# Expert gates of a mixture-of-experts layer: spread by DRAM broadcasts instead of a selection matmul

## Chip, cores and metric

One Trainium2 chip, all 8 cores, one image (3136 tokens of 64 channels) on each; the cores exchange nothing. The metric is the device time of the slowest core, in microseconds (us).

## What is computed

The network is a similarity convolution, a conformer block (two FFNs, attention, a convolution of 31 taps) and, last, a layer of 16 experts. The change is in the last one, of which the reference is:

```python
logits = jnp.einsum('bsd,de->bse', x, gate_w) + gate_b
probs = jax.nn.softmax(logits, axis=-1)
top_probs, top_idx = jax.lax.top_k(probs, 2)
top_probs = top_probs / jnp.sum(top_probs, axis=-1, keepdims=True)
dispatch = jnp.sum(jax.nn.one_hot(top_idx, n_experts) * top_probs[..., None], axis=-2)
h1 = jnp.einsum('bsd,edh->bseh', x, w1)
h2 = jnp.einsum('bsd,edh->bseh', x, w2)
hidden = jax.nn.silu(h1) * h2
expert_out = jnp.einsum('bseh,eho->bseo', hidden, w3)
return jnp.einsum('bseo,bse->bso', expert_out, dispatch)
```

All 16 experts are computed for every token, and the result of each is multiplied by its gate (`dispatch`, of which 14 of 16 are zero) and summed. t is the layer's input after the block, x its layer norm.

## The kernel before

The last block of the program (from line 1111) does the experts. Tokens stand along the free axis, in 7 chunks (NQC) of QC = 448 tokens, each chunk 4 tiles of TOK = 112 tokens. An outer loop runs over the chunks and an inner one over the 16 experts (`pe_experts`, line 1203 on). The order of every engine's instructions is written out by hand; semaphores alone tie the engines.

For expert e, TensorE makes h1 and h2 by six float16 matmuls of 64 rows (line 1216: high part of the weights by high and low part of x, low part of the weights by high part of x). w1 and its input lie on partitions 0 to 63, w2 and its input on 64 to 127, so a matmul of h1 and one of h2 can run side by side. The results go to one of 3 slots (banks 0 to 5 of PSUM). ScalarE applies Silu (line 1266), VectorE multiplies by h2 into HB (line 1297). Experts go in pairs q = 0 to 7. `pe_pair` (line 1136, four records in the trace for its two float32 matmuls) multiplies the hidden values of both experts by w3 into bank 6, the even expert's result on partitions 0 to 63 and the odd one's on 64 to 127; it comes after the matmuls of expert 2q + 3, so the pair of experts 14 and 15 falls into the next chunk, at its expert 1.

The gates must stand the same way: the even expert's gate of each token on 64 partitions, the odd one's on the other 64. `pe_spread` (line 1172) makes that by one float16 matmul of a selection matrix `sel16` with DPT (the gates, turned, as high and low part) into bank 7, at every even expert; `act_spread` (line 1243) copies bank 7 to DB, and `dve_scale` (line 1286) multiplies bank 6 by DB into OF (pair 0) or TM (others). GpSimd adds TM to OF (line 1310). At expert 3 of the next chunk `pe_finish` (line 1183) folds the two halves of OF and turns them to token rows in bank 7, VectorE adds them to the token sum in OUT (line 1291), and SyncE stores the chunk (line 1591).

Gates come by a route of VectorE stages (`route`, lines 1428 to 1476): group 0 is chunk 0, done ahead; group 1 is the other 24 tiles, in chunk 0 between the experts (REST_AFTER). The last stage, "operands", adds the two weighted one-hots to DP (line 1470), casts the high part to DPX (line 1474) and subtracts the low part (line 1476). `pe_turn` (line 1156) turns 4 tiles of DPX for chunk i + 1 at expert 13 of chunk i into bank 7 (four float16 matmuls with the identity), and `act_turn` (line 1161) copies them to DPT. In chunk 0, `pe_tokens` (line 1195) turns token tiles in bank 7 as well (float32 transposes). Bank 7 is thus shared by spread, turn, tokens and finish, and each of them waits until the one before has been read.

KB, 128 partitions of 25 KB, holds keys in the attention and is free in this block, as are the heads 2 and 3 of QB but for DPT.

Of the kernel before, what the change touches and what calls it, by code (L numbers as in the profile page):

```python
# [21 lines left out]
TOK = 112  # L22
# [54 lines left out]
def build(nc, x, tables, trig, iota, sel, params, dw, w_conv, w_f1u, w_f1d, w_f2u, w_f2d,  # L77
          wqk, wv, wo, w_pw1, w_pw2, w_gate, b_gate, w_e1, w_e2, w_e3, out):
    with ExitStack() as ctx:
# [67 lines left out]
        SWAPS = [slice(CH * c + 2 * PAD if c else 0, CH * (c + 1) + 2 * PAD) for c in range(NCH)]  # L147
        SWAP_PARTS = [c + 1 for c in range(NCH)]
        kbf = KB[:, :, :].rearrange("p h t -> p (h t)").bitcast(F32)
        stage = kbf[:, 0:EXPERTS * HID].rearrange("p (e n) -> p e n", e=EXPERTS)  # L150
        stage3 = kbf[:, 2 * EXPERTS * HID:2 * EXPERTS * HID + EXPERTS // 2 * 128].rearrange("p (q n) -> p q n", n=128)
        HI4 = [Z2[:, :].bitcast(F16), G[:, :].bitcast(F16)]
# [20 lines left out]
        def isem(name):  # L173
            return sem(name)
# [30 lines left out]
        dp_zeroed, dp_turned, dp_copied, spread_ready, spread_copied = [  # L205
            isem(n) for n in ("dp_zeroed", "dp_turned", "dp_copied", "spread_ready", "spread_copied")]
        shift_added, out_added = isem("shift_added"), isem("out_added")

# [900 lines left out]
        with nc.Block() as block:  # L1111
# [26 lines left out]

            def spread_at(i, e, first):

                if e % 2 or (first and e == 0):
                    return None
                return (i - 1, PAIRS - 1) if e == 0 else (i, (e - 2) // 2)

# [6 lines left out]
            def pe_turn(pe, c):  # L1153

                for t in range(TC):
                    mm = pe.matmul(ps[:, 7, TOK * t:TOK * (t + 1)], DPX[:, TC * c + t, :], ident16[0:TOK, 0:TOK], start=True, stop=True)
                mm.then_inc(dp_turned, 1)

            def act_turn(act, c):
                act.wait_ge(dp_turned, c + 1)  # L1160
                act.activation(DPT[:, QC * c:QC * (c + 1)], ps[:, 7, 0:QC], ACT.Copy).then_inc(dp_copied, 1)

            def pe_spread(pe, i, q):

                pe.wait_ge(dp_copied, min(i + 1 + (2 * q + 2 > TURN_AT), NQC))
                if i == 0 and 2 * q + 2 > TOKENS_AFTER[0]:

                    pe.wait_ge(tok_copied, sum(e < 2 * q + 2 for e in TOKENS_AFTER))
                pe.wait_ge(spread_copied, i * PAIRS + (q + 1))
                if q == 1:  # L1170
                    pe.wait_ge(fin_added, i + 1)
                pe.matmul(ps[:, 7, 0:QC], sel16[0:C, q, :], DPT[0:C, ds(i * QC, QC)], start=True, stop=True).then_inc(spread_ready, 1)  # L1172

            def pe_finish(pe, i, last=False):

                pe.wait_ge(sum_done, i * (PAIRS - 1) + (PAIRS - 1 + 2 - last))
                pe.wait_ge(spread_copied, i * PAIRS + (PAIRS + 1 + (not last)))
                if last:
                    pe.wait_ge(scaled_ready, i * PAIRS + PAIRS + 2)
                for t in range(TC):  # L1180
                    terms = [OF] + [TM[:, (PAIRS - 1) % 2, :]] * last
                    for k, term in enumerate(terms):
                        mm = pe.matmul(ps[0:TOK, 7, C * t:C * (t + 1)], term[:, TOK * t:TOK * (t + 1)], tb("fold")[:, 0:C],  # L1183
                                       start=(k == 0), stop=(k == len(terms) - 1))
                mm.then_inc(fin_ready, 1)
# [18 lines left out]
            def pe_experts(pe, i, first):  # L1204
                for e in range(EXPERTS):

                    pe.wait_ge(hid_ready, i * EXPERTS + e + 1)
                    s = hidden_slot(i, e)
                    if first and e == 2:

                        pe.wait_ge(lo_ready, 4 * NCH - 2)
                    terms = ((e_hi, 0), (e_hi, 1), (e_lo, 0))
                    for n, (w, part) in enumerate(terms):
                        for k in range(2):
                            rows = slice(C * k, C * (k + 1))
                            mm = pe.matmul(ps[:, 2 * s + k, 0:QC], w[rows, e, :], XHL[rows, part, ds(i * QC, QC)],  # L1216
                                           start=(n == 0), stop=(n == len(terms) - 1))
                    mm.then_inc(h_ready, 1)
                    if e == 2 and first:


                        pe.wait_ge(lo_ready, 4 * NCH)
                        pe_gates(pe, 1)
                        pe.wait_ge(route_step[0], 14)
                        pe_turn(pe, 0)
                    if spread_at(i, e, first):
                        pe_spread(pe, *spread_at(i, e, first))
                    if pair_at(i, e, first):
                        pe_pair(pe, *pair_at(i, e, first))
                    if e == 3 and not first:  # L1230
                        pe_finish(pe, i - 1)
                    if first and e in TOKENS_AFTER:
                        pe_tokens(pe, TOKENS_AFTER.index(e))
                    if e == TURN_AT and i + 1 < NQC:
                        if first:
                            pe.wait_ge(route_step[1], 14)
                        pe.wait_ge(spread_copied, i * PAIRS + (e - 1) // 2 + 1)
                        pe_turn(pe, i + 1)

            def act_spread(act, i, q):  # L1240
# [37 lines left out]

            def dve_scale(dve, i, q):
                dve.wait_ge(eo_ready, i * PAIRS + (EO_SLOTS + q + 1))  # L1280
                dve.wait_ge(spread_copied, i * PAIRS + (q + 2))
                if q == 0:
                    dve.wait_ge(fin_ready, i + 1)
                else:
                    dve.wait_ge(sum_done, i * (PAIRS - 1) + max(q, 2))
                dve.tensor_tensor(TM[:, q % 2, :] if q else OF, DB[:, q % 2, :], ps[:, 6, 0:QC], ALU.mult).then_inc(scaled_ready, 1)  # L1286

            def dve_finish(dve, i):
                dve.wait_ge(fin_ready, i + 2)
# [23 lines left out]
            def _(pe):  # L1313
# [67 lines left out]
                pe_experts(pe, 0, True)  # L1381
                for i in range(1, NQC):
                    pe_experts(pe, i, False)
                pe_spread(pe, NQC - 1, PAIRS - 1)
                pe_pair(pe, NQC - 1, PAIRS - 1)
                pe_finish(pe, NQC - 1, last=True)

            @block.scalar
            def _(act):
                act.preload_act_table_set(LN_EXP)  # L1390

                def inverse(u):
                    act.wait_ge(den_ready, u + 1)
                    if u >= NCH:
                        act.wait_ge(on_ready, u - NCH + 1)
                act_power(act, 0, inverse, lden_ready, rden_ready, lambda u: ps[:, u % 4, 0:CH], SQ, 0.0, -1.0, 2 * NCH)
                act_norm_pair(act, LN_CONV, "cb_conv")
                for c in range(NCH):
                    act.wait_ge(glu_ready, c + 1)
                    act.activation(SQ[:, hcol(c)], ps[:, 4 + c, 0:CH], ACT.Sigmoid, bias=pc("pw1_bg")).then_inc(sig_ready, 1)  # L1400

                act.wait_ge(halo_ready, 4)
                act.wait_ge(ci_ready, NCH)
                for cols in SWAPS:
                    for row in range(2):
                        act.activation(CX[C * row:C * (row + 1), cols], CI[C * (1 - row):C * (2 - row), cols], ACT.Copy).then_inc(swap_ready, 1)
                for c in range(NCH):
                    act.wait_ge(conv_ready, c + 1)
                    act.activation(Z[:, hcol(c)], G[:, hcol(c)], ACT.Silu, bias=pc("bn_bias"), scale=pc("bn_scale")).then_inc(act_ready, 1)
                act.preload_act_table_set(LN_EXP)  # L1410
                act_norm_pair(act, LN_FFN2, "cb_ffn2")
                act_ffn(act, 1, "f2_b1")
                act.preload_act_table_set(LN_EXP)
                act_norm_pair(act, LN_OUT)
                for u, (c, h) in enumerate(DUPS):
                    act.wait_ge(dup_ready, 2 * NCH + u + 1)
                    act.activation(XHL[:, 0, HALF * h + CH * c:HALF * h + CH * (c + 1)], ps[:, 4 + u % 4, 0:CH], ACT.Copy).then_inc(hi_ready, 1)
                act.preload_act_table(ACT.Silu)
                act_tanh(act, 0)

                act_experts(act, 0, True)
                for i in range(1, NQC):
                    act_experts(act, i, False)
                act_spread(act, NQC - 1, PAIRS - 1)

            @block.vector
            def _(dve):
                def route(group, stage):
# [39 lines left out]
                    else:  # L1468
                        dve.wait_ge(done, 11)
                        dve.tensor_tensor(DP[:, g, :], DP[:, g, :], OH[:, g, :], ALU.add).then_inc(done, 1)  # L1470
                        dve.wait_ge(done, 12)

                        dve.wait_ge(dp_zeroed, 1)
# [110 lines left out]
            @block.sync  # L1584
            def _(sp):

                for i in range(NQC):

                    sp.wait_ge(fin_added, i + 2)
                    tiles = slice(TC * i, TC * (i + 1))  # L1590
                    sp.dma_start(out.rearrange("(n p) c -> p n c", p=TOK)[:, tiles], OUT[:, tiles, :]).then_inc(stored, 16)
# [123 lines left out]
```

## Time and profile before

| | us |
|---|---|
| median of 3 runs (lowest, highest) | 965.31 (963.63, 1032.08) |
| the profiled execution, device time | 966.75 |
| its span, first to last instruction, slowest core (core 7) | 965.0 |
| spans of the 8 cores | 956.7 to 965.0 |
| the experts' block in it, from about | 806.9 |
| one chunk, finish to finish | 20.15 |

How to read it: one execution was taken by the hardware profiler. The page gives busy time by engine, and the chain of work that ended last. The timeline lists instructions by start; "x4" are four records merged, with the time from the first one's start to the last one's end. Ends of TensorE's matmuls are modelled and overlap, so what an instruction costs TensorE is the distance from its start to the next start. A name is the program's allocation, not the view: PR holds SL, HB, DB, TM and OF; QB holds DPX and DPT; V holds OUT, DP and OH. Where a bracket stands behind a row, it is the idle time before it and who ended it.

### The profile page before, as it was taken

The page shows a single profiled execution, that of the slowest core. Times are in us where ns is not written, and L with a number is a line of the kernel's source. Part 1 is how long each engine was busy: PE and PEld are TensorE (multiplying, and loading weights), DVE is VectorE, ACT ScalarE, POOL GpSimd, SP SyncE. Part 2 cuts the span into 40 slices and gives each one's busy share as a digit, 9 for nine tenths or more (in the row PEclk, how much of TensorE's full clock was granted, in tenths as well). Part 3 has the DMA queues.
Part 4 walks back from the last instruction along what each step waited for, and adds up shares of the span by engine and source line. Part 5 has one row for each costly group of instructions (what it writes and reads, how often), then busy time and mean ns, then how long its engine had stood idle before and what let it go on. Part 6 is the DMA issues. An engine that isn't in the chain of part 4 may idle for free. (4 is left out here: it accounts for less than half of the span.)

```text
span 965.0 us, 19593 instructions; the slowest of 8 cores (956.7 to 965.0 us)
## 1 busy us (share of the span) xinstructions
PE 884.9 (92%) x7992; PEld 331.6 (34%) x7992; DVE 700.4 (73%) x997; ACT 647.9 (67%) x1266; POOL 147.9 (15%) x136
## 2 busy tenths in 40 slices
PE   4999999889898999999989989999898997899998
PEld 3543443334333332222222222223244443333333
DVE  3678776467799998988989879920159648877775
ACT  3655655874356768888888878899863476565654
POOL 0599100017000000000000000000100001343433
PEclk9999999999699999999999999999999999999999
DMA  8000000006100000000000000000000000000000
GB/s 209 2 1 1 2 1 1 0 1 169 33 2 2 2 2 1 1 2 1 2 2 1 2 1 1 2 2 1 2 0 1 1 1 1 5 6 6 6 6 11
DMA packets 11290, 11.92 MB, mean 12 GB/s; under 512 B 8288, under 2 KB 9120, under 8 KB 11040
## 3 DMA queue, kind: packets, MB, share of 16 engines
q1 hardware_dynamic: 10400, 8.41, 3.6%
q0 software_dynamic: 512, 1.61, 0.6%
q8 instruction: 63, 1.03, 0.4%
q10 hardware_dynamic: 288, 0.66, 0.2%
q14 instruction: 27, 0.22, 0.1%
HBM read 5.05 MB, written 0.80 MB: 6 GB/s over the span
## 5 line engine op out<-in xcount | busy, mean ns | idle before, releaser
L1060 ACT ACTIVATE PR<-ps 128x512 f32<-128x512 f32 (+2 forms) x700 | 334.3, 638 | 96.0 <-PE ps L1022 93.1
L742 DVE TENSOR_REDUCE pmx<-ps 128x2 f32<-128x896 f32 x343 | 356.3, 1087 | 47.6 <-PE ps L730 44.8
L1022 PE MATMUL ps<-QB,KB 98*32 98x512 f16 (+2 forms) x2800 | 204.1, 363 | 14.0 <-ACT QB L775 7.2
L992 PE MATMUL ps<-PR,V 128*32 128x512 f32 (+2 forms) x1400 | 167.4, 553 | 1.1 <-ACT PR L1060 1.1
L453 DVE TENSOR_TENSOR PR<-PR 128x784 f32<-128x784 f32 x100 | 97.9, 1032 | 33.7 <-ACT PR L533 33.7
L1022 PEld LDWEIGHTS ps<-QB,KB 98*32 98x32 f16 x2800 | 62.6, 95 | 159.8 <-ACT PR L1060 103.1
L533 ACT ACTIVATE PR<-ps 128x784 f32<-128x784 f32 x100 | 76.0, 827 | 53.8 <-PE ps L408 53.2
L730 PE MATMUL ps<-G,hall 64*128 64x448 f16 x560 | 93.2, 363 | 11.0 <-DVE pmx L742 10.9
L1266 ACT ACTIVATE PR<-ps 128x448 f32<-128x448 f32 x112 | 61.2, 549 | 49.1 <-PE ps L1216 48.1
L1297 DVE TENSOR_TENSOR PR<-PR,ps 128x448 f32<-128x448 f32 x112 | 69.3, 621 | 31.5 <-ACT PR L1266 31.5
L427 PE MATMUL ps<-PR,V 128*64 128x392 f32 x400 | 73.5, 501 | 1.9 <-DVE PR L453 1.9
L1576 POOL TENSOR_SCALAR X<-X,par 128x392 f32<-128x392 f32 x4 | 5.1, 1286 | 455.7 <-POOLq L965 455.7
L1216 PE MATMUL ps<-XHL,e_hi 64*128 64x448 f16 x448 | 71.2, 352 | 0.4 <-DVE V L1439 0.4
L1310 POOL TENSOR_TENSOR PR<-PR 128x448 f32<-128x448 f32 x48 | 54.5, 1136 | 98.7 <-DVE PR L1286 98.7
L730 PEld LDWEIGHTS ps<-G,hall 64*128 64x128 f16 x560 | 24.9, 93 | 114.8 <-DVE pmx L742 56.2
L1136 PE MATMUL ps<-PR,e 128*64 128x448 f32 x224 | 54.5, 564 | 5.1 <-DVE PR L1286 5.1
L408 PE MATMUL ps<-XHL 64*128 64x392 f16 x600 | 57.6, 327 | 1.0 <-PEq L245 0.9
L1216 PE MATMUL ps<-XHL,e_lo 64*128 64x448 f16 x224 | 49.3, 349 | 0.0
L1074 DVE COPY XHL<-ps 128x512 f32<-128x512 f32 (+2 forms) x7 | 4.3, 621 | 58.8 <-PE ps L992 58.8
L992 PEld LDWEIGHTS ps<-PR,V 128*32 128x32 f32 x1400 | 35.7, 111 | 28.7 <-ACT PR L1060 13.1
L573 PE MATMUL ps<-QB,tab 128*128 128x392 f32 x80 | 35.1, 520 | 4.6 <-DVE QB L609 2.6
L408 PEld LDWEIGHTS ps<-XHL 64*128 64x128 f16 x600 | 26.1, 94 | 36.4 <-issue 20.6
(222 smaller groups left out, 902.8 us busy)
## 6 DMA issues: line engine op xcount, KB each, us to landing
KB<-in_w_e SPq DMA_DIRECT2D x2, 512.0 KB, 8.6
QB<-Z SPq DMA_DIRECT2D x8, 112.0 KB, 2.6
KB<-G SPq DMA_DIRECT2D x8, 112.0 KB, 3.3
xt<-in_x SPq DMA_DIRECT2D x2, 392.0 KB, 7.0
out<-V SPq DMA_DIRECT2D x7, 112.0 KB, 2.0
QB<-Z SPq DMA_DIRECT2D x8, 84.0 KB, 2.8
KB<-G SPq DMA_DIRECT2D x8, 84.0 KB, 2.6
tab<-in_tables ACTq DMA_DIRECT2D x1, 576.0 KB, 4.3
```

The source lines that it names most:

```text
L408: mm = pe.matmul(ps[:, 2 * s + h, 0:CH], XHL[rows, key_part, key0(j):key0(j) + 128], XHL[rows, part, ds(i * CH + HALF * h, CH)], start=(t ...
L427: mm = pe.matmul(ps[64 * h:64 * h + 64, 6 + i % 2, 0:CH], T0[:, k, :], SM[:, n % NSM, CH * h:CH * (h + 1)], start=(k == 0), stop=(k == KT ...
L453: dve.tensor_tensor(SM[:, n % NSM, :], r, r, ALU.mult).then_inc(simsq_ready, 1)
L533: act.activation(RL[:, n % RELU_SLOTS, :].rearrange("p (h n) -> p h n", h=2), ps[:, 2 * s:2 * s + 2, 0:CH], ACT.Relu).then_inc(relu_ready, 1)
L730: mm = pe.matmul(ps[:, bank + e, 0:QC], q, k, start=True, stop=True)
L742: dve.tensor_reduce(pmx[:, 2 * n:2 * n + 2, kc:kc + 1], ps[:, 3 + 2 * (g % 2):5 + 2 * (g % 2), 0:QC], AX.X, ALU.max).then_inc(max_read[g % ...
L992: mm = pe.matmul(ps[32 * h:32 * h + 32, 7, 0:w], V[:, k, 32 * h:32 * h + 32], PR[:, k % PV_SLOTS, h, 0:w], start=(k == 0), stop=(k == KT - 1))
L1022: mm = pe.matmul(ps[KEY_TILE * q:KEY_TILE * (q + 1), score_bank(i, n), 0:AWIDTHS[i]], KB[0:MROW + 2, h, keys], QB[0:MROW + 2, h, chunk(i)] ...
L1060: act.activation(PR[:, j % PV_SLOTS, h, 0:AWIDTHS[i]], ps[:, score_bank(i, n), 0:AWIDTHS[i]], ACT.Exp).then_inc(exp_ready, 1)
L1216: mm = pe.matmul(ps[:, 2 * s + k, 0:QC], w[rows, e, :], XHL[rows, part, ds(i * QC, QC)], start=(n == 0), stop=(n == len(terms) - 1))
L1266: act.activation(SL[:, e % NH, :], ps[:, 2 * hidden_slot(i, e), 0:QC], ACT.Silu).then_inc(gsilu_ready, 1)
L1297: dve.tensor_tensor(HB[:, e % NH, :], SL[:, e % NH, :], ps[:, 2 * hidden_slot(i, e) + 1, 0:QC], ALU.mult).then_inc(hid_ready, 1)
```

## The change

From chunk 1 on no spread matmul and no copy of one are made. The turn of chunks 1 to 6 transposes DP itself, in float32, into 16 partitions of bank 7 (four transposes), and ScalarE copies them to GT (16 partitions, in QB). The stage "operands" of group 1 ends after the addition, so the cast and the subtraction of lines 1474 and 1476 stay for chunk 0 only. SyncE stores the chunk's 16 rows of 448 gates to a DRAM tensor (28 KB), waits until they have landed, and issues 16 transfers: each reads one expert's row and writes it to 64 partitions (64 rows of 1792 bytes, 112 KB), two to each slot of a ring of 14 in KB. `dve_scale` reads that slot and waits for its semaphore in place of `spread_copied`. Chunk 0 keeps the old way. The transfers for chunk i + 2 are issued ahead of the store of the output of chunk i. The finish waits for `fin_added` itself, the second spread's wait for it having gone.

```diff
+        GATE_SLOTS = 14
+        GB = kbf[:, 0:GATE_SLOTS * QC].rearrange("p (a n) -> p a n", a=GATE_SLOTS)
+        GT = QB[0:EXPERTS, 2:4, :].rearrange("p h t -> p (h t)").bitcast(F32)
+        gate_rows = nc.dram_tensor("gate_rows", [EXPERTS, T], F32, kind="Internal").ap()
...
-                if e % 2 or (first and e == 0):
+                if e % 2 or (first and e == 0) or i > 1 or (i == 1 and e):
                     return None
...
+            def broadcast_of(i, q):
+                n = PAIRS * (i - 1) + q
+                return n % GATE_SLOTS, n // GATE_SLOTS
...
                 for t in range(TC):
-                    mm = pe.matmul(ps[:, 7, TOK * t:TOK * (t + 1)], DPX[:, TC * c + t, :], ident16[0:TOK, 0:TOK], start=True, stop=True)
+                    if c:
+                        mm = pe.transpose(ps[0:EXPERTS, 7, TOK * t:TOK * (t + 1)], DP[:, TC * c + t, :], tab[0:TOK, TAB["ident"], 0:TOK])
+                    else:
+                        mm = pe.matmul(ps[:, 7, TOK * t:TOK * (t + 1)], DPX[:, t, :], ident16[0:TOK, 0:TOK], start=True, stop=True)
...
-                if q == 1:
-                    pe.wait_ge(fin_added, i + 1)
...
-                pe.wait_ge(spread_copied, i * PAIRS + (PAIRS + 1 + (not last)))
+                if i == 0:
+                    pe.wait_ge(spread_copied, PAIRS + 1)
+                elif not last:
+                    pe.wait_ge(dp_copied, i + 2)
+                pe.wait_ge(fin_added, i + 1)
...
-                dve.wait_ge(spread_copied, i * PAIRS + (q + 2))
+                if i:
+                    slot, turn = broadcast_of(i, q)
+                    dve.wait_ge(gate_landed[slot], 32 * (turn + 1))
+                    gates = GB[:, slot, :]
+                else:
+                    dve.wait_ge(spread_copied, q + 2)
+                    gates = DB[:, q % 2, :]
...
+                        if group:
+                            return
                         dve.wait_ge(done, 12)
...
+                def spread_gates(c):
+                    cols = slice(QC * c, QC * (c + 1))
+                    sp.wait_ge(dp_copied, c + 1)
+                    sp.dma_start(gate_rows[:, cols], GT[:, cols]).then_inc(rows_stored, 16)
+                    sp.wait_ge(rows_stored, 16 * c)
+                    for q in range(PAIRS):
+                        slot, turn = broadcast_of(c, q)
+                        if turn:
+                            sp.wait_ge(scaled_ready, 2 + PAIRS * c + q - GATE_SLOTS + 1)
+                        for k in range(2):
+                            sp.dma_start(GB[C * k:C * (k + 1), slot, :], gate_rows[2 * q + k:2 * q + k + 1, cols].broadcast_to([C, QC])).then_inc(gate_landed[slot], 16)
+                spread_gates(1)
                 for i in range(NQC):
+                    if i + 2 < NQC:
+                        spread_gates(i + 2)
                     sp.wait_ge(fin_added, i + 2)
```

## Rows read from the trace of the kernel before

**Rows 1.** The page: busy time by engine, and the chain by engine.
```profile
PE 884.9 (92%) x7992; PEld 331.6 (34%) x7992; DVE 700.4 (73%) x997; ACT 647.9 (67%) x1266; POOL 147.9 (15%) x136
...
PE 22%; DVE 3%; ACT 2%; issue 1%; POOL 0%; DVEq 0%; POOLq 0%
```

**Rows 2.** Stretch by stretch, core 7: the chunk from finish to finish (us, busy).
```profile
880.95:901.10 20.15, 20.15 (x148) 7.32 (x148) 14.59 (x26) 11.92 (x25) 7.95 (x7) 1.00 0.03 7
```

**Rows 3.** Groups of instructions, 720 to 966 us: busy us, mean ns.
```profile
L1243 ACT ACTIVATE PR<-ps 128x448 f32<-128x448 f32 x56 | 30.3, 541 | 1.0 <-PE ps L1172 1.0
...
L1172 PE MATMUL ps<-QB,sel 64*128 64x448 f16 x56 | 19.6, 350 | 0.8 <-ACT QB L1161 0.6
```

**Rows 4.** Timeline of TensorE, one pair's round: start, us.
```profile
883.39 0.97 PE L1136 MATMUL ps<-PR,e 128*64 128x448 f32 x4
884.30 0.55 PE L1216 MATMUL ps<-XHL,e_hi 64*128 64x448 f16 x4
...
884.88 0.35 PE L1172 MATMUL ps<-QB,sel 64*128 64x448 f16 x1
...
885.72 0.97 PE L1136 MATMUL ps<-PR,e 128*64 128x448 f32 x4
```

**Rows 5.** Timeline of TensorE, the round with the turn.
```profile
893.62 0.37 PE L1156 MATMUL ps<-ident,QB 112*128 112x112 f16 x4
893.92 0.55 PE L1216 MATMUL ps<-XHL,e_hi 64*128 64x448 f16 x4
...
894.62 0.36 PE L1172 MATMUL ps<-QB,sel 64*128 64x448 f16 x1
...
895.48 0.97 PE L1136 MATMUL ps<-PR,e 128*64 128x448 f32 x4
```

**Rows 6.** Timeline of all engines, around the finish of a chunk.
```profile
877.64 0.97 PE L1136 MATMUL ps<-PR,e 128*64 128x448 f32 x4
...
879.75 1.14 POOL L1310 TENSOR_TENSOR PR<-PR 128x448 f32<-128x448 f32 x1 [1.31 <-DVE PR L1286]
...
879.97 0.97 PE L1136 MATMUL ps<-PR,e 128*64 128x448 f32 x4
...
880.94 1.00 PE L1183 MATMUL ps<-tab,PR 128*112 128x64 f32 x8
```

**Rows 7.** Timeline of TensorE: expert 4, behind the finish.
```profile
881.87 0.55 PE L1216 MATMUL ps<-XHL,e_hi 64*128 64x448 f16 x4
```

**Rows 8.** Timeline of VectorE: the scalings (line 1286) of pairs 0 and 1.
```profile
882.32 0.61 DVE L1286 TENSOR_TENSOR PR<-PR,ps 128x448 f32<-128x448 f32 x1
...
884.65 0.61 DVE L1286 TENSOR_TENSOR PR<-PR,ps 128x448 f32<-128x448 f32 x1
```

**Rows 9.** Timeline of VectorE in the first chunk: the last routing stage.
```profile
830.05 0.36 DVE L1474 CAST QB<-V 112x384 f16<-112x384 f32 x1
830.45 0.56 DVE L1476 TENSOR_TENSOR QB<-V,QB 112x384 f16<-112x384 f32 x1
```

**Rows 10.** Timeline of TensorE in the first chunk.
```profile
821.38 0.65 PE L1195 MATMUL ps<-tab,X 128*112 128x128 f32 x4
...
832.21 0.97 PE L1136 MATMUL ps<-PR,e 128*64 128x448 f32 x4 [0.97 <-DVE PR L1286]
```

**Rows 11.** The transfers of line 938: issue ns min/median/max, and landing.
```profile
L938 SPq DMA_DIRECT2D QB<-Z x16: 564/576/1592, 222.8 to 241.9; - x16
...
DMA to landing us min/median/max: 2.1/3.2/5.2
```

**Rows 12.** The transfers of line 1591: landing.
```profile
DMA to landing us min/median/max: 2.0/2.0/2.1
```

**Rows 13.** DMA queues, 220 to 250 us.
```profile
q1 hardware_dynamic: 1536, 3.21, 41.0%
```

**Rows 14.** Groups of instructions, 224 to 246 us, beside the transfers: busy us, mean ns.
```profile
L742 DVE TENSOR_REDUCE pmx<-ps 128x2 f32<-128x896 f32 x18 | 18.6, 1086 | 2.0 <-PE ps L735 1.2 <-PE ps L730 0.6
```

**Rows 15.** The page: the same group over the whole span.
```profile
L742 DVE TENSOR_REDUCE pmx<-ps 128x2 f32<-128x896 f32 x343 | 356.3, 1087 | 47.6 <-PE ps L730 44.8
```

More of the change, by code:

```diff
@@ L207, in build @@
         shift_added, out_added = isem("shift_added"), isem("out_added")
+        rows_stored, gate_landed = isem("rows_stored"), [isem(f"gate_landed_{k}") for k in range(GATE_SLOTS)]
         SIM_SLOTS, RELU_SLOTS, SQ_SLOTS = 3, 5, NSM
@@ L1160, in act_turn @@
                 act.wait_ge(dp_turned, c + 1)
-                act.activation(DPT[:, QC * c:QC * (c + 1)], ps[:, 7, 0:QC], ACT.Copy).then_inc(dp_copied, 1)
+                if c:
+                    act.activation(GT[:, QC * c:QC * (c + 1)], ps[0:EXPERTS, 7, 0:QC], ACT.Copy).then_inc(dp_copied, 1)
+                else:
+                    act.activation(DPT[:, 0:QC], ps[:, 7, 0:QC], ACT.Copy).then_inc(dp_copied, 1)
             def pe_spread(pe, i, q):
-                pe.wait_ge(dp_copied, min(i + 1 + (2 * q + 2 > TURN_AT), NQC))
-                if i == 0 and 2 * q + 2 > TOKENS_AFTER[0]:
+                pe.wait_ge(dp_copied, 1 + (2 * q + 2 > TURN_AT))
+                if 2 * q + 2 > TOKENS_AFTER[0]:
                     pe.wait_ge(tok_copied, sum(e < 2 * q + 2 for e in TOKENS_AFTER))
                 pe.wait_ge(spread_copied, i * PAIRS + (q + 1))
-                if q == 1:
-                    pe.wait_ge(fin_added, i + 1)
                 pe.matmul(ps[:, 7, 0:QC], sel16[0:C, q, :], DPT[0:C, ds(i * QC, QC)], start=True, stop=True).then_inc(spread_ready, 1)
@@ L1235, in pe_experts @@
                         if first:
-                            pe.wait_ge(route_step[1], 14)
-                        pe.wait_ge(spread_copied, i * PAIRS + (e - 1) // 2 + 1)
+                            pe.wait_ge(route_step[1], 12)
+                            pe.wait_ge(spread_copied, (e - 1) // 2 + 1)
+                        else:
+                            pe.wait_ge(fin_added, i + 1)
                         pe_turn(pe, i + 1)
@@ L1280, in dve_scale @@
                 dve.wait_ge(eo_ready, i * PAIRS + (EO_SLOTS + q + 1))
-                dve.wait_ge(spread_copied, i * PAIRS + (q + 2))
+                if i:
+                    slot, turn = broadcast_of(i, q)
+                    dve.wait_ge(gate_landed[slot], 32 * (turn + 1))
+                    gates = GB[:, slot, :]
+                else:
+                    dve.wait_ge(spread_copied, q + 2)
+                    gates = DB[:, q % 2, :]
                 if q == 0:
@@ L1285, in dve_scale @@
                     dve.wait_ge(sum_done, i * (PAIRS - 1) + max(q, 2))
-                dve.tensor_tensor(TM[:, q % 2, :] if q else OF, DB[:, q % 2, :], ps[:, 6, 0:QC], ALU.mult).then_inc(scaled_ready, 1)
+                dve.tensor_tensor(TM[:, q % 2, :] if q else OF, gates, ps[:, 6, 0:QC], ALU.mult).then_inc(scaled_ready, 1)
             def dve_finish(dve, i):
@@ L1383, in _ @@
                     pe_experts(pe, i, False)
-                pe_spread(pe, NQC - 1, PAIRS - 1)
                 pe_pair(pe, NQC - 1, PAIRS - 1)
@@ L1423, in _ @@
                     act_experts(act, i, False)
-                act_spread(act, NQC - 1, PAIRS - 1)
             @block.vector
```

## The prediction

> **What bounds the kernel now.** I read the page first: TensorE is busy 92% of the span, and the chain that ended last lies on it far more than on any other engine [rows 1]. That share mixes stages, so I cut the experts' block into its chunks. From one finish to the next a chunk takes 20.15 us, TensorE is busy in all of it at a granted clock of 1.00 (its 2.4 GHz level), VectorE in 14.59, ScalarE in 11.92, GpSimd in 7.95 [rows 2]. What TensorE issues sets the end here, unless a loop through the other engines is nearly as long. The timeline shows the round of a pair: the w3 matmuls start at 883.39, the first expert at 884.30, the spread at 884.88, and the next w3 matmuls at 885.72, so a round is 0.91 + 0.58 + 0.84 = 2.33 us [rows 4]. Eight rounds are 18.64; the finish adds 0.93 (880.94 to 881.87 [rows 6, 7]), the turn 0.30 (893.62 to 893.92 [rows 5]), and about 0.3 is waiting.
>
> **Removed: 48 spreads.** The profile has 56 of them, and as many copies of 541 ns on ScalarE [rows 3]; chunk 0 keeps 8. A record's 350 ns is latency, not cost. An expert has six matmuls of the same shape, three on either half of the rows, and takes 0.58 [rows 4], so one stream is 0.19. A spread lies on the lower half alone. Expert plus spread takes 0.84 against 0.58 for an expert, a difference of 0.26, part of which can be the passage to the full-width w3 matmuls. So a removed spread gives 0.19 at its stream, at most 0.26, and 0 if the round is held otherwise. What could hold it is the loop w3, scaling, w3: the scaling of 884.65 ends at 885.26, 0.46 before TensorE asks [rows 8, 4]. That slack is more than 0.26, and VectorE has 5.5 us to spare in a chunk, so I take 0.19. The last spread stands in the tail, where TensorE waits for VectorE anyway; 47 x 0.19 = 8.9 us. The removed ScalarE copies are worth nothing by themselves: TensorE is the busy engine.
>
> **Waits that go.** In the turn's round, from 893.62 to 895.48, 1.86 us pass; 0.30 is the turn and 1.42 an ordinary remainder (884.30 to 885.72), so 0.14 is the spread waiting until ScalarE has emptied bank 7 [rows 5, 4]. It goes in chunks 1 to 5: 0.7. After the finish, 880.94 to 883.39 is 2.45 against 0.93 + 1.42 = 2.35: the spread waits 0.10 for bank 7 to be added [rows 6, 7, 4]. Six times: 0.6.
>
> **Chunk 0.** The cast and subtraction of group 1 go. From the start of the one to the end of the other VectorE spends 0.96 us, and TensorE stands 0.97 waiting for VectorE right behind them [rows 9, 10]. Overlapping starts make it 0.9 gained. At either end: 0 if ScalarE's Silu is next late, 0.97 if all of the stall goes.
>
> **Added on TensorE: float32 turns.** Four float32 transposes of 128 columns take 0.65 from first start to last end [rows 10], the four float16 ones 0.37 [rows 5]; the new ones have 112 columns and 16 weights. Between nothing and 0.28 more each time; by the price of the finish's float32 matmuls (8 of 64 columns in 0.93, so 448 columns in 0.81) up to 0.51 more. I take 0.15, the nearest row being the transposes: 6 x 0.15 = 0.9 lost.
>
> **The wait that takes their place.** The finish needs GpSimd's last addition. It ends at 879.75 + 1.14 = 880.89, and the finish starts at 880.94, 3.30 after the last pair's matmuls at 877.64; the pair between took 0.97, not 0.91, so TensorE already waited 0.06 [rows 6, 4]. With a round of 2.14 TensorE gets there after 2.14 + 0.91 = 3.05, while VectorE and GpSimd need the same 3.30. The stall grows to 0.25, by 0.19; at 6 finishes 1.1 lost. Between 0 (if the missing copy lets the Silu ahead of it come sooner) and 0.25 more.
>
> **Added: transfers.** Per chunk one store and 16 broadcasts on SyncE, which is otherwise idle but for the output's store. That store of chunk i is queued behind the gates of chunk i + 2; its data are ready at expert 3 of the next chunk and the gates at expert 13, so it goes some 11 us later than now. Nobody waits for it: for the last two chunks no gates stand ahead. Rows for the new transfers: 112 KB over 32 partitions of the attention's keys took 576 ns to issue and 3.2 us to land, 5.2 at most [rows 11]; the output's store landed in 2.0 [rows 12]. So 16 x 0.58 = 9.3 us of issuing, plus the wait for the store of 2.0, in a chunk of 18.6. The engines: 1536 packets kept 16 of them 41% of 30 us, 0.13 us each [rows 13]; a broadcast has 64, so 4 per engine, 0.5 us. Both fit, at about half.
> Is the first gate in time? Now the scaling of pair 0 comes 20.15 + 882.32 - 893.62 = 8.85 us after the turn's start [rows 8, 5]. With three spreads (0.57) and a wait (0.14) less, a turn 0.15 and a stall 0.19 longer, the need is at 8.5. The gates: turn 0.45, copy 0.65 with its semaphores, store 2.1, two issues 1.2, landing 3.2: 7.6 with a margin of 0.9. Later pairs are served every 1.2 us and used every 2.14, so only the first can be late. While it waits on VectorE, the hidden products of the next experts stand behind it, and TensorE runs out of slots. At a landing of 5.2 it is 1.1 late. The ring of 14 never holds the SyncE: a slot taken again was scaled six pairs before. VectorE reading beside transfers costs nothing: its reduction took 1086 ns beside the attention's transfers [rows 14] and 1087 on the mean [rows 15].
> The Trainium skill, "DMA: Bandwidth & Descriptors", section "Rules for kernel authors", speaks against this form: two transfers to disjoint halves of the partitions serialize, and one of 128 partitions is wanted. Here that would cost only engine time, of which the rows show half to be free, and no run yet shows a broadcast of one row to 128 partitions.
>
> **Sum.** Gains 8.9 + 0.7 + 0.6 + 0.9 = 11.1; losses 0.9 + 1.1 = 2.0; net 9.1 us. The profiled execution's 966.75 becomes 957.65. It lies 1.44 above the median of the runs, 965.31; taken from that, 956.2 us.
>
> **Rivals.**
> A, the spread gives its whole 0.26: 47 x 0.07 = 3.3 more, 952.9. For it: the 0.84 in the timeline. Against: one stream is 0.19, and the slack of the scaling loop falls to 0.2.
> B, a round shrinks by half of that (0.10), because TensorE then meets VectorE's products: 4.5 less, 960.7. For it: VectorE and ScalarE are chained within each round. Against: VectorE is busy 14.59 of 20.15 [rows 2].
> C, the first gate of each chunk is late, by up to 1.1: 6 x 1.1 = 6.6 less gained, 962.8; half of that, 959.5. For it: a chain of four steps in 8.5 us. Against: the margin of 0.9 at median landings.
> D, the other side: the transfers set the pace. All 64 rows of a broadcast read the same 1792 bytes of DRAM, on eight cores at once, and no row shows such a source. It decides from (18.6 - 2.0) / 16 = 1.04 us per transfer; at 1.26 alone a chunk is as long as before. At the slowest issue seen, 1592 ns [rows 11], 16 are 25.5 us, 5.3 over 20.15; six chunks 32 us: 997. Against: 0.58 and 0.5 us per transfer above.
> By the Trainium skill, the same page, section "Anatomy of one DMA", a transfer costs 2.0 us plus its bytes at 436 GB/s, 2.3 for 112 KB; if those were paid one after the other, 16 would be 36 us, and six chunks some 95 us more. But the 0.58 us issues with landings of 3.2 show them overlapping [rows 11].
>
> **How the numbers follow.** The forecast 0.56, A 0.13, B 0.12, C 0.12, D 0.05, and 0.02 for something else. Range 952.0 to 961.5: it takes in A, B and half of C, and leaves out D and late gates at their worst, together under 0.2. A 2% change is what a measurement of this kernel can tell from none: 946.0 or 984.6. All cases but D are within it, so faster 0.02, same 0.94, slower 0.04.
>
> **What would show it.** In the profile after: a chunk of 18.6 us from finish to finish; rounds of 2.14; 8 records of the spread; the turn at 0.45; a finish that waits about 0.25 for GpSimd; no wait of TensorE of 0.97 in chunk 0. VectorE's scaling of pair 0 must not wait for a transfer; if it does, C holds. Broadcasts issued every 0.6 us, landing in about 3. If the spacing is over 1 us, or scalings of later pairs wait for transfers, D holds. A round that stays above 2.2 with no transfer waited for is B. The prediction is wrong if the chunk does not shorten by 1.3 to 2 us.

## The result, and the profile after

The changed kernel takes 955.15 us (median of 5 runs) against 965.31 before; the ratio is 0.9903, its 95% interval 0.9887 to 0.9919. It is faster by 1.0%, which is less than the 2% that the forecast set as the mark between faster and same. One run of each kernel was slow (1032.08 and 1045.92 us; in the latter the cores of one die had a mean granted clock of 0.84 to 0.86 instead of 0.98 to 0.99), and the ratio leaves both out. The forecast was 956.2, in a range of 952.0 to 961.5. The profiled execution took 954.11 us; its slowest core is now core 3.

```profile
span 952.3 us, 19456 instructions; the slowest of 8 cores (947.0 to 952.3 us)
...
PE 872.4 (92%) x7944; PEld 326.4 (34%) x7944; DVE 697.0 (73%) x995; ACT 630.3 (66%) x1218; POOL 148.0 (16%) x136
...
KB<-gate_rows SPq DMA_DIRECT2D x96, 112.0 KB, 4.4
```

TensorE's share is what it was [rows 1], with 48 matmuls less; the 96 broadcasts of 112 KB are the last row.

The other parts of the network vary between cores and executions by some microseconds: the first expert's matmul starts at 799.3 to 806.9 us before, and at 798.0 to 803.0 after. So for what follows I measure the stretch of the experts on each core, from that matmul to the last instruction, and take the median of the 8 cores. On most cores it repeats within 0.2 us, but for the last finish, of which more below.

| us, median of the 8 cores | before | after | difference |
|---|---|---|---|
| first expert to the finish of chunk 0 | 33.69 | 32.86 | -0.83 |
| finish to finish, mean of five | 20.23 | 18.75 | -1.48 each |
| last but one finish to the last | 17.98 | 16.65 | -1.33 |
| last finish to the end | 4.64 | 5.77 | +1.13 |
| the stretch of the experts | 157.47 | 149.05 | -8.42 |

(33.69 + 5 x 20.23 + 17.98 + 4.64 gives the last line but for rounding. The ends of the spans are read to 0.1 us, so the last two lines are good to some 0.03. One chunk of the five is 0.3 longer than the others in both kernels, so a usual one is 20.16 and 18.69.)

The timeline of TensorE after the change, core 3 (start us, us, engine, line, operation):

```profile
872.19 0.97 PE L1141 MATMUL ps<-PR,e 128*64 128x448 f32 x4
873.22 1.00 PE L1201 MATMUL ps<-tab,PR 128*112 128x64 f32 x8
874.15 0.55 PE L1234 MATMUL ps<-XHL,e_hi 64*128 64x448 f16 x4
...
881.82 0.97 PE L1141 MATMUL ps<-PR,e 128*64 128x448 f32 x4
882.73 0.55 PE L1234 MATMUL ps<-XHL,e_hi 64*128 64x448 f16 x4
...
883.30 0.54 PE L1234 MATMUL ps<-XHL,e_hi 64*128 64x448 f16 x4
...
883.97 0.97 PE L1141 MATMUL ps<-PR,e 128*64 128x448 f32 x4
884.87 0.55 PE L1167 MATMUL ps<-tab,V 112*16 112x112 f32 x4
885.35 0.55 PE L1234 MATMUL ps<-XHL,e_hi 64*128 64x448 f16 x4
...
886.59 0.97 PE L1141 MATMUL ps<-PR,e 128*64 128x448 f32 x4
```

These answer to [rows 4 to 7]. A round is now 883.97 - 881.82 = 2.15 us (2.33 before), and nothing stands between the two experts at 882.73 and 883.30. The turn takes 884.87 to 885.35, 0.48, and behind it 1.24 pass until the next w3 matmuls at 886.59, as in a round without it (882.73 to 883.97): the spread's wait is gone. The finish starts 1.03 behind the w3 matmuls of 872.19, so it waits 0.12 for GpSimd, 0.06 more than before. VectorE, same core:

```profile
874.25 0.42 DVE L1317 TENSOR_TENSOR V<-ps,V 112x256 f32<-112x256 f32 x1 [0.76 <-PE ps L1201]
874.60 0.61 DVE L1312 TENSOR_TENSOR PR<-KB,ps 128x448 f32<-128x448 f32 x1
...
884.09 1.19 DVE L1323 TENSOR_TENSOR PR<-PR,ps 128x448 f32<-128x448 f32 x2 [0.42 <-ACT PR L1286]
885.19 0.61 DVE L1312 TENSOR_TENSOR PR<-KB,ps 128x448 f32<-128x448 f32 x1
```

The finish's addition (line 1317) ends and the scaling of pair 0 follows at 874.60 at once, as before [rows 8]: the gates are there. It also shows something that the forecast missed: the products of both experts now run back to back ("x2", 1.19 us), since ScalarE's Silus do.

The transfers, by their lines: the broadcasts, the store of the rows, and the output's store; durations are issues in ns, min/median/max.

```profile
L1623 SPq DMA_DIRECT2D KB<-gate_rows x96: 445/581/1383, 830.9 to 935.0; - x96
...
DMA to landing us min/median/max: 2.8/4.4/5.8
```

```profile
L1616 SPq DMA_DIRECT2D gate_rows<-QB x6: 308/308/342, 829.3 to 923.7; - x6
...
DMA to landing us min/median/max: 1.5/1.5/1.6
```

```profile
DMA to landing us min/median/max: 2.0/5.1/5.7
```

And SyncE's issues in one chunk of core 3:

```profile
867.33 0.31 SPq L1616 DMA_DIRECT2D gate_rows<-QB  x1
868.88 9.82 SPq L1623 DMA_DIRECT2D KB<-gate_rows  x16
878.74 0.57 SPq L1631 DMA_DIRECT2D out<-V  x1
```

Sixteen broadcasts take 9.8 us to issue, 0.61 each, in a chunk of 18.69. They land in 4.4 us in the median on this core; by core the median goes from 2.9 to 4.6, and six of the eight cores have 2.9 to 3.3, about what the attention's transfers took (3.2 [rows 11], 3.2 to 3.7 by core). The output's store, which is issued behind all 16, lands in 5.1 on this core and in 2.6 to 5.1 by core, instead of 2.0 [rows 12]. No engine is seen to wait for a broadcast on any core.

### The profile page after: what moved, and what is told of

Its sections match the earlier page's. It is cut to its first block and busy times, and to the rows that moved or that the text cites. A ratio compares the mean times of both kernels' runs of the same rounds, so it can differ in the third digit from the quotient of the medians.

```text
span 952.3 us, 19456 instructions; the slowest of 8 cores (947.0 to 952.3 us)
## 1 busy us (share of the span) xinstructions
PE 872.4 (92%) x7944; PEld 326.4 (34%) x7944; DVE 697.0 (73%) x995; ACT 630.3 (66%) x1218; POOL 148.0 (16%) x136
## 5 line engine op out<-in xcount | busy, mean ns | idle before, releaser
L1323 DVE TENSOR_TENSOR PR<-PR,ps 128x448 f32<-128x448 f32 x112 | 66.8, 620 | 24.3 <-ACT PR L1286 24.3
L1602 POOL TENSOR_SCALAR X<-X,par 128x392 f32<-128x392 f32 x4 | 5.1, 1286 | 452.6 <-POOLq L970 452.6
L1234 PE MATMUL ps<-XHL,e_hi 64*128 64x448 f16 x448 | 62.7, 352 | 0.4 <-DVE V L1463 0.4
L1234 PE MATMUL ps<-XHL,e_lo 64*128 64x448 f16 x224 | 40.8, 349 | 0.0
```

The lines of the kernel that those rows point to most:

```text
L1323: dve.tensor_tensor(HB[:, e % NH, :], SL[:, e % NH, :], ps[:, 2 * hidden_slot(i, e) + 1, 0:QC], ALU.mult).then_inc(hid_ready, 1)
```

## The experiments

Every kernel here is the changed one with one edit, so "after" is the kernel to compare with. A chunk's time is taken as in the table: the mean of five, and of that the median of the cores, in the one profiled execution of each kernel. Its eight cores agree within 0.02 us, but for experiments 7 and 8 and where it is said.

**1. What one spread costs TensorE.**

```diff
+                    if i and e % 2 == 0 and e < TURN_AT and (i > 1 or e > 3):
+                        pe.wait_ge(fin_added, i + (e > 3))
+                        pe.wait_ge(dp_copied, i + 1)
+                        pe_unread(pe, 1)
```

(`pe_unread(pe, n)` issues n float16 matmuls of `sel16` with DPT into bank 7, which nobody reads.)

> The changed kernel with 40 of its 48 spread matmuls put back on TensorE, read by nobody: no copy, no wait for a copy. Theory (a spread costs TensorE one stream of 0.19 us): the round of a pair goes from 2.14 back to about 2.33 us, a chunk from 18.69 to 18.69 + 7 x 0.19 = 20.0, the stretch of the experts 40 x 0.19 = 7.4 us longer, 0.8% of the time. Rival A (0.26 each): 10.4 us longer. Rival B (0.10 or less; the gain came from the copies and waits): 4 us or less.

A chunk took 19.93 us, 1.18 longer for 7 spreads; the stretch 155.94, 6.9 longer for 40. TensorE of core 3 (line 1190 is the unread spread, line 1205 the finish):

```profile
869.51 0.97 PE L1141 MATMUL ps<-PR,e 128*64 128x448 f32 x4
...
870.99 0.35 PE L1190 MATMUL ps<-QB,sel 64*128 64x448 f16 x1
...
871.84 0.97 PE L1141 MATMUL ps<-PR,e 128*64 128x448 f32 x4
...
874.17 0.97 PE L1141 MATMUL ps<-PR,e 128*64 128x448 f32 x4
875.07 1.00 PE L1205 MATMUL ps<-tab,PR 128*112 128x64 f32 x8
```

A round is 2.33 us again, 0.18 to 0.19 more than in the kernel after. The finish starts 0.90 behind its w3 matmuls, so the 0.12 that it waited for GpSimd are gone: seven spreads less that wait are the 1.18. The time was 961.74 us, ratio 0.9963 to before (0.9950 to 0.9976), while after stands at 0.9903. So one stream it is, 0.18 to 0.19, and rival A's 0.26 and B's 0.10 are both out.

**2. What one copy costs.**

```diff
                     act.activation(SL[:, e % NH, :], ps[:, 2 * hidden_slot(i, e), 0:QC], ACT.Silu).then_inc(gsilu_ready, 1)
+                    if i and e % 2 == 0 and (i > 1 or e > 5):
+                        act.activation(DB[:, (e // 2) % 2, :], X[:, 0:QC], ACT.Copy)
```

> The changed kernel with 45 copies of 128 x 448 float32 put back on ScalarE at the places of the old ones (from SBUF to SBUF, read by nobody), no spread matmul. Theory (the copies are worth nothing by themselves): rounds stay at 2.14 us, a chunk stays within 0.2 us of 18.69; what may return is VectorE's product of the odd expert coming later and with it a finish that waits for GpSimd, up to 0.15 a chunk. Rival (ScalarE's copies held the round): rounds of 2.2 to 2.33, 3 to 8 us in all.

A chunk took 19.43 us, 0.68 longer: the theory fell. ScalarE, VectorE and TensorE of core 7, in the same round:

```profile
881.34 0.54 ACT L1286 ACTIVATE PR<-ps 128x448 f32<-128x448 f32 x1 [0.88 <-PE ps L1234]
881.78 0.57 ACT L1293 ACTIVATE PR<-X 128x448 f32<-128x448 f32 x1
882.25 0.54 ACT L1286 ACTIVATE PR<-ps 128x448 f32<-128x448 f32 x1
```

```profile
882.81 0.62 DVE L1325 TENSOR_TENSOR PR<-PR,ps 128x448 f32<-128x448 f32 x1 [0.28 <-PE ps L1141]
883.35 0.61 DVE L1314 TENSOR_TENSOR PR<-KB,ps 128x448 f32<-128x448 f32 x1
```

```profile
881.79 0.97 PE L1141 MATMUL ps<-PR,e 128*64 128x448 f32 x4
...
884.11 0.97 PE L1141 MATMUL ps<-PR,e 128*64 128x448 f32 x4
...
886.26 0.97 PE L1141 MATMUL ps<-PR,e 128*64 128x448 f32 x4
```

The even expert's Silu starts at 881.34, the copy at 881.78 holds the odd one's until 882.25, VectorE's product of it waits until 882.81 (its row names the w3 matmuls, whose end at 882.76 is as near; but the program lets a product wait only for the w3 matmuls of two pairs back, so it is the Silu, which ends at 882.79), the scaling follows at 883.35 and ends at 883.96. Only then can the w3 matmuls start, at 884.11, 2.32 behind those of 881.79. From one w3 start to its scaling's end this is 2.17 us, against 885.80 - 883.97 = 1.83 in the kernel after: more than a round of 2.15. The next round has a free start and takes 2.15 again, so every second one loses 0.17: four times in a chunk, the 0.68.

**3. Is it ScalarE's load, or the place in its order?** The same 45 copies, behind the Silu of the odd expert (`e % 2` for `e % 2 == 0`, from expert 7 in chunk 1), and, in another kernel, the copies in the old place together with the spreads of experiment 1.

> The 45 copies behind the odd expert's Silu instead of behind the even one's, no spreads. Theory (it is the place in ScalarE's order that costs): ScalarE has 1.0 us idle there, rounds of 2.14 us, a chunk within 0.1 of 18.75 us. Rival (it is ScalarE's load or its traffic): 19.4 us as with the copies behind the even one.

> Both put back on the changed kernel: the 40 unread spread matmuls and the 45 copies on ScalarE. Alone they made a chunk 1.18 and 0.68 us longer. Theory (a copy costs because the odd expert's Silu has to wait for it; with a spread ahead of the odd expert that Silu comes 0.19 later anyway and the copy is hidden): a chunk of 19.9 to 20.1 us, less than the sum. Rival (two costs on two resources that add up): 20.6 us.

Behind the odd expert the copies cost nothing, a chunk of 18.76:

```profile
882.17 1.11 ACT L1286 ACTIVATE PR<-ps 128x448 f32<-128x448 f32 x2 [0.56 <-PE ps L1234]
883.17 0.57 ACT L1293 ACTIVATE PR<-X 128x448 f32<-128x448 f32 x1
```

Two Silus in a row (1.11), then the copy, then idle time. Spreads and copies together made a chunk of 20.03, less than the 18.75 + 1.18 + 0.68 = 20.61 of a sum: with a spread on TensorE the odd expert's h1 comes later, and the copy fits ahead of its Silu. Rounds are 2.33 us as with the spreads alone, and a chunk is 0.10 longer than with them alone (19.93), as the finish waits about 0.09 for GpSimd again. So the two removals of this change are not two gains. The matmul was the bound; but had it gone alone, the copy's loop would have kept 0.68 of a chunk's gain.

**4. Chunk 0.** The early `return` of the last routing stage is taken out, so group 1 is cast and subtracted again.

> The changed kernel with the cast and the subtraction of group 1 kept in chunk 0. Theory: TensorE's stall of 0.97 us ahead of the sixth pair comes back, first expert to first finish 0.9 us longer, nothing else. Rival: another wait hides them, 0.

First expert to first finish took 33.86 us against 32.86: 1.00 (0.9 expected). The table has 0.83 for it, because the float32 turn, 0.18 longer, falls in the same stretch. But the whole stretch was 148.93, not longer than 149.05, which led to the next one: the tail was 1.1 shorter.

**5. The tail.** In the kernel after, TensorE of core 7 ends so:

```profile
943.74 0.97 PE L1141 MATMUL ps<-PR,e 128*64 128x448 f32 x4 [1.01 <-DVE PR L1312]
945.51 2.88 PE L1201 MATMUL ps<-tab,PR 128*112 128x64 f32 x16 [0.80 <-DVE PR L1312]
```

The last finish, 16 matmuls, takes 2.88 us, on seven of eight cores before it took 1.76. The clock by stretches (the last three columns are granted clock, DMA share and GB/s):

```profile
942.00:944.00 2.00, 0.98 (x6) 0.23 (x4) 1.59 (x3) 0.41 (x1) 0.99 (x2) 1.00 0.00 0
944.00:945.00 1.00, 0.71 (x4) 0.00 (x0) 0.25 (x1) 0.00 (x0) 0.86 (x1) 1.00 0.00 0
945.00:946.00 1.00, 0.49 (x5) 0.52 (x5) 0.37 (x1) 0.00 (x0) 0.00 (x0) 0.95 0.00 0
946.00:947.00 1.00, 1.00 (x7) 1.00 (x7) 0.00 (x0) 0.00 (x0) 0.00 (x0) 0.50 0.00 0
```

The granted clock goes from 1.00 (2.4 GHz) to 0.50 (1.2 GHz) inside the finish, after TensorE had been busy in 0.98 of 2 us and 0.71 of 1 us. Before, the last spread stood in the first of these gaps. Two kernels: one unread spread put back there, ahead of the last pair, and eight of them filling both gaps. The edit of the second:

```diff
+                pe.wait_ge(fin_added, NQC)
+                pe_unread(pe, 4)
                 pe_pair(pe, NQC - 1, PAIRS - 1)
+                pe_unread(pe, 4)
                 pe_finish(pe, NQC - 1, last=True)
```

> The changed kernel with one unread spread matmul put back ahead of the last pair, where TensorE waits anyway. In the profile after, the last finish (16 matmuls) takes 2.9 to 3.2 us at a granted clock that falls to 0.50, where before it took 1.8 to 2.3. Theory (the longer idle stretch of TensorE in the tail cost the clock): the last finish goes back to 1.8 to 2.3 us, the kernel ends about 1 us earlier. Rival (the clock fell for another reason): 2.9 to 3.2 stays.

> The changed kernel with eight unread spread matmuls in the tail, four ahead of the last pair and four behind it, so that TensorE hardly stands idle. One of them did nothing in seven cores of eight: the last finish still took 2.7 to 3.0 us. Theory (TensorE's idle stretches in the tail let the granted clock fall, and how far into the finish it falls depends on when it happens): with the gaps filled the clock stays at 1.00 and the last finish takes 1.8 us on all cores, the stretch of the experts 147.9 instead of 149.05 us. Rival (the fall has nothing to do with the idle stretches): 2.7 to 3.2 us stays. In the time this is 0.1%, under what its interval can tell from nothing.

One spread put back changed one core of eight (1.76), the others took 2.7 to 3.0: the theory that the missing spread alone had cost the clock fell. Eight of them gave 1.77 us on all eight cores, and the shortest stretch of all, 147.95. Core 7:

```profile
942.09 0.93 PE L1190 MATMUL ps<-QB,sel 64*128 64x448 f16 x4
943.17 0.97 PE L1141 MATMUL ps<-PR,e 128*64 128x448 f32 x4 [0.16 <-DVE PR L1316]
944.08 0.93 PE L1190 MATMUL ps<-QB,sel 64*128 64x448 f16 x4
944.95 1.77 PE L1205 MATMUL ps<-tab,PR 128*112 128x64 f32 x16
```

Filling the gaps is enough. The filled kernel reaches the last finish at the same point as the kernel after, 16.65 us behind the finish before it, and the granted clock stayed at 1.00 through the finish on all eight cores instead of on none. But that the last spread's absence is what lost the 1.13 us is not shown, and the moment of the tail counts too. Other kernels here have the tail's code of the kernel after and reach it later: those of experiments 4, 8 and 2, by 1.0, 1.7 and 4.1 us in the median, had 1.76 on eight, six and seven cores. But 6.8 us later (experiment 1) the finish took 2.8 to 3.1 on all eight, and 7.7 us later (spreads and copies) 1.76 on five. What sets the moment of the fall stays open, and with it how much of the 1.13 is the spread's. In the time, the filled kernel is at 0.9897 of before (0.9880 to 0.9915; 954.73 us): not to be told from after's 0.9903.

**6. Do the transfers cost anything?** The transfers of chunk 1 only; later chunks read the same slots again, so they apply chunk 1's gates.

> The changed kernel with the transfers of chunk 1 only; chunks 2 to 6 read the same eight slots again, so they apply chunk 1's gates. 85 of 102 gate transfers are gone, turns and copies stay. Theory (transfers are hidden): the stretch of the experts and a chunk of 18.69 us are unchanged within 0.1 us each. Rival (transfers slow the engines' reads or make VectorE wait now and then): up to 0.3 us a chunk less.

149.04 us, a chunk of 18.76: the same. And the same bytes in twice as many transfers, of 32 partitions:

> The changed kernel with each broadcast cut into two of 32 partitions: 32 transfers of 56 KB in a chunk, the same bytes. Issuing now takes 0.61 us for 112 KB and 0.31 for 28 KB. Theory (SyncE's issuing and the 16 engines are the two rates, both under half used): if issuing costs 0.45 each, 32 x 0.45 + 1.6 = 16.0 us of a chunk of 18.7: no change, though late pairs come close. If 0.6 each: 32 x 0.6 + 1.6 = 20.8, a chunk 2.1 longer, 11 us in all. Rival (transfers are bound by bytes alone): no change.

149.04 us, a chunk of 18.76 again. An issue took 0.42 us in the median, and the 32 of a chunk 14.4 us in all; on core 3 they stretch over as much as 17:

```profile
871.48 16.96 SPq L1625 DMA_DIRECT2D KB<-gate_rows  x32
```

On two cores one chunk was 0.3 and 0.7 us longer, and on four of the eight VectorE is seen to wait for gates, 0.2 to 0.6 us in all. (A third core lost 0.75 ahead of the first finish; so did core 3 of the kernel before, which has no such transfers.) The pace of 32 is near the edge.

**7. The point from which they decide**, 64 transfers of 16 partitions a chunk:

```diff
-                        for k in range(2):
-                            sp.dma_start(GB[C * k:C * (k + 1), slot, :], gate_rows[2 * q + k:2 * q + k + 1, cols].broadcast_to([C, QC])).then_inc(gate_landed[slot], 16)
+                        n = 128 // 8
+                        for k in range(8):
+                            row = 2 * q + n * k // C
+                            sp.dma_start(GB[n * k:n * (k + 1), slot, :], gate_rows[row:row + 1, cols].broadcast_to([n, QC])).then_inc(gate_landed[slot], 16)
```

> Each broadcast cut into four of 16 partitions: 64 transfers of 28 KB in a chunk, the same bytes. Theory (issue pace decides once 64 issues and the wait for the store exceed the chunk): at 0.4 us each 64 x 0.4 + 1.6 = 27.2 us a chunk against 18.7, 8.5 longer; five to six chunks, 45 us in all, about 1000 us; VectorE's scalings wait for transfers and the gates of a pair come every 3.2 us. Rival (bytes alone): no change.

1039.06 us, ratio 1.0759 (1.0733 to 1.0784). A chunk took 32.2 us. SyncE and VectorE of core 1:

```profile
896.76 0.48 SPq L1616 DMA_DIRECT2D gate_rows<-QB  x1
898.66 30.00 SPq L1625 DMA_DIRECT2D KB<-gate_rows  x64
...
929.17 0.48 SPq L1616 DMA_DIRECT2D gate_rows<-QB  x1
```

```profile
907.45 0.62 DVE L1312 TENSOR_TENSOR PR<-KB,ps 128x448 f32<-128x448 f32 x1 [2.03 <-issue]
```

The 64 issues take 30.00 us, 0.47 each, and with the two stores and the wait for one of them SyncE's period is 929.17 - 896.76 = 32.41 us: the chunk. SyncE never rests, and VectorE waits some 2 us for every pair. It is the number of issues, not the bytes, which are the same in all three; nor do the transfers pile up behind the issues, for they land in 1.9 us in the median on this core, sooner than the larger ones. My 0.4 us an issue was too low; the mechanism of rival D is real, 4 times the transfers away.

**8. How late may the gates be?** `TURN_AT = EXPERTS - 1` for `EXPERTS - 3`.

> The turn at expert 15 instead of 13 of each chunk, so that the store and the broadcasts start 2.14 us later against the need. In the profile after, the first broadcast of a chunk is issued 2.7 us after the turn starts and the scaling of pair 0 comes 8.4 us after it; landing at 2.8 to 4.4, the first pair's two transfers are there 6.1 to 7.7 us after the turn. Theory (a margin of 0.7 to 2.3 us): with 2.14 less, VectorE waits 0 to 1.4 us once a chunk, 0 to 8 us in all. Rival (the need moves too, or landings are faster): no change.

From chunk 2 on next to nothing changed: finish to finish stayed at 18.7 us (19.0 in the fourth of the five) on all cores but core 6, which had one of 18.9 and one of 22.6. Chunk 1 became longer on seven of eight cores, by 1.0 to 4.1. SyncE and VectorE's wait on core 2, where it was 4.1:

```profile
827.85 0.34 SPq L1616 DMA_DIRECT2D gate_rows<-QB  x1
831.41 10.08 SPq L1623 DMA_DIRECT2D KB<-gate_rows  x16
850.91 0.31 SPq L1616 DMA_DIRECT2D gate_rows<-QB  x1
852.44 10.31 SPq L1623 DMA_DIRECT2D KB<-gate_rows  x16
```

```profile
DVE PR L1312 <- DMA KB<-gate_rows: 2.4, 1, 2.4
```

The first broadcast of chunk 2 is issued 1.53 us behind the store of the rows, that of chunk 1 3.56 behind it: the first store landed 2 us later than the others, as it did by some 1.5 to 2 on six other cores. In the kernel after the first store landed as soon as the rest on all eight, so it need not be late; why it was here stays open.

The margin itself can be read in the trace of the kernel after. Over its eight cores and six chunks the first pair's transfers had landed 1.8 to 2.9 us before VectorE scaled with them, the first chunk included. Without 2.15 of that about nothing is left, and VectorE waited 0.2 us at most for the first pair of chunks 2 to 6. (The chunk of 22.6 on core 6 has its fourth pair's gates 2.0 us late.) The smallest margin of any pair in the kernel after was 1.1 us, at the second pair of one chunk on core 3: the first pair is not always the one that comes nearest to being late.

## Why the prediction was right, and where it missed

- **The bound.** TensorE's issue set the end of the chunk, as the forecast said, and its sum for a chunk, -8 x 0.19 - 0.24 + 0.34 = -1.42, measured -1.48.
- **The spread at 0.19:** the round fell by 0.18, and experiment 1 put 0.18 to 0.19 back. Right.
- **"The removed ScalarE copies are worth nothing by themselves":** the failed step. With the matmul gone they would have cost 0.68 a chunk in their old place (experiments 2 and 3). I had measured the slack of the loop w3, scaling, w3 (0.46) in the kernel before, and that slack was not fixed: the copy comes ahead of the odd expert's Silu, and it is the spread that hides it. With the spread in place the copy costs 0.10, so the statement holds for the kernel before and not for the kernel that the sum describes. The number came out because the change removes both, not because the step was right.
- **The two waits for bank 7**, 0.14 and 0.10: gone.
- **The float32 turn**, +0.15: +0.18 (0.48 against 0.30). Right.
- **The wait for GpSimd,** +0.19: +0.06. The direction was right; the size was missed, since the Silus back to back bring the product, the scaling and the addition forward. That is the lower end I had named.
- **Chunk 0**, 0.9: 1.00, the upper end (0.97) and a little over.
- **The tail at nothing:** missed by 1.13 us. The last spread was off the path by its own time, but the last finish ran for the greater part at the lower granted clock and took 2.9 us instead of 1.8. The sum had no term for the clock in the tail. Filled gaps bring the 1.1 back (experiment 5); what made the clock fall earlier than before is open. This is why the stretch gained 8.42 and not 9.55, against 9.1.
- **The transfers** were hidden, C and D did not occur. The margin was undersized: 0.9 forecast, 1.8 to 2.9 for the first pair. The need came 874.60 + 18.69 - 884.87 = 8.42 after the turn, as worked out (8.5), but the first pair had landed 5.9 to 7.2 after it and not 7.6; the store took 1.5 instead of 2.1. "Only the first can be late" was wrong, for a second pair had the smallest margin, 1.1. Two slips changed nothing: eight of the 16 transfers in [rows 11] are of 84 KB, not 112, and go to QB; and D's 1.26 leaves out the wait for the store, with which it is (20.15 - 2.0) / 16 = 1.13. The fit of 2.0 us plus bytes at 436 GB/s, which the prediction cites from the Trainium skill, is given there for transfers that GpSimd issues; these are issued by SyncE.

By the median the time fell by 10.2 us, by the stretch of the experts 8.4. The rest lies in the parts ahead of it, which the change does not touch: their end lay 1.3 us earlier in the profiled execution of after (median of the cores), and executions differ there by as much. That the median came within 1.1 us of the forecast is in part luck: the tail took 1.1 us from the gain, and the parts ahead happened to give that and more.

The Trainium skill, "DMA: Bandwidth & Descriptors", section "Rules for kernel authors", advises one transfer of 128 partitions over two to disjoint halves, since the two serialize. What that would save is not shown, as no run here has one of 128. In experiment 6 twice as many transfers of half the size left a chunk at 18.76 us, and in experiment 7 it was SyncE's issuing, 30.00 us for 64, that made them dear.

## What to carry to other kernels

A small operation that is spread over an engine at its limit (here a selection matmul of 0.19 us in every round of 2.33) can be moved to the DMA queue if the data are known early enough (here 5.9 to 7.2 us passed from the turn to the landing of the first gates); count issues against the period first (0.4 to 0.6 us each here), then bytes. The slack of a loop must be worked out with the order that will stand after the change: an instruction that is hidden behind what one removes comes into sight. And a tail has to be read together with its granted clock: the same 16 matmuls took 1.8 or 2.9 us here, depending on the gaps ahead of them and on the moment.

## What the runs showed that I had not expected

- A broadcast of one 1792-byte DRAM row to 64 partitions behaves like the attention's transfers of 84 and 112 KB: 0.58 us to issue in the median, and medians of 2.9 to 4.6 us to land on the eight cores at once (2.6 to 6.5 in all).
- Cutting a transfer in two lowers an issue's time from 0.58 to 0.42 us only; in four, the mean is 0.47.
- The granted clock fell from 1.00 to 0.50 inside the last finish, after gaps of about 1.0 and 0.8 us on TensorE, and 16 matmuls took 2.9 us instead of 1.8; with the gaps filled it stayed at 1.00 through the finish on all cores. In the kernel before, with gaps of 0.8 and 0.8, seven cores of eight had passed the finish before it fell.
